# First feed-forward: POOL forms the second of two differences of the logits, DVE the first

## What was changed

POOL forms `MID` from the same operands, and DVE no longer does. DVE keeps `GAP`; the join is moved behind the normalisation of tile k+2 and the addition of the biases of tile k-1. On POOL, step k is now the power for tile k+2, `MID` of tile k, and the sum for tile k-2 (before: the power for k+3 and the sum for k). New waits: POOL's `MID` waits for all twelve steps of the network and for the join of the tile before; DVE's last step of the network waits for POOL's `MID` of the tile before; ScalarE, ahead of overwriting a tile's logits, waits for `GAP` as well as `MID`.

```diff
@@ on POOL @@
-                    root_pool(pool, S, 2)
-                    for k in range(TILES):
-                        if k + 3 < TILES:
-                            root_pool(pool, S, k + 3)
+                    def middle(k):
+                        pool.wait_ge(S["net"], 12 * k + 12)
+                        if k:
+                            pool.wait_ge(S["low"], 2 * k)
+                        pool.tensor_tensor(MID, L[k % 2], bc(half, E0), ALU.subtract).then_inc(S["mid"], 1)
+
+                    def summed(k):
                         pool.wait_ge(S["sc"], 4 * k + 4)
...
                         pool.tensor_tensor(t[:, 0, :], t[:, 0, :], t[:, 1, :], ALU.add).then_inc(S["sum"], 1)
+
+                    for k in range(TILES + 2):
+                        if k + 2 < TILES:
+                            root_pool(pool, S, k + 2)
+                        if k < TILES:
+                            middle(k)
+                        if k >= 2:
+                            summed(k - 2)
@@ on ScalarE @@
                         if k >= 2 and q == 0:
+                            act.wait_ge(S["gap"], k - 1)
                             act.wait_ge(S["mid"], k - 1)
@@ on DVE @@
                         net.need(n)
+                        if k:
+                            dve.wait_ge(S["mid"], k)
                         net.go(dve.tensor_scalar(half, both, 0.5, None, ALU.mult))
...
                         dve.tensor_tensor(GAP, l, bc(low1, E0), ALU.subtract).then_inc(S["gap"], 1)
-                        net.need(12)
-                        dve.tensor_tensor(MID, l, bc(half, E0), ALU.subtract).then_inc(S["mid"], 1)
+
+                    def joined(k):
                         dve.wait_ge(S["gap"], k + 1)
                         dve.wait_ge(S["mid"], k + 1)
...
                         if 1 <= k <= TILES:
                             biased(k - 1)
+                        if k < TILES:
+                            joined(k)
```

## The program it belongs to

```python
def _L0_ffn_ref(hidden_states, router_w, router_b, expert_w, expert_b):
    TOP_K = 2
    ...
    logits = (h @ router_w.T + router_b).reshape(T, O, E)
    probs = jax.nn.softmax(logits.astype(jnp.float32), axis=-1)
    w, sel = jax.lax.top_k(probs, TOP_K)
    w = w / jnp.sum(w, axis=-1, keepdims=True)
    ...
    c = jnp.zeros((T, E), dtype=h.dtype).at[t_idx, sel].add(w)
    expert_out = jnp.einsum('th,eoh->teo', h, expert_w) + expert_b[None, :, :]
    final = jnp.einsum('te,teo->to', c, expert_out)
```

## The kernel as it stood

| | before |
|---|---|
| median of 3 runs | 2024.77 us (2020.79 to 2026.5) |
| profiled execution, its own time | 2024.94 us |
| its span in the profile | 2023.1 us |
| busy over the span: PE, DVE, ACT, POOL | 87%, 60%, 41%, 41% |

### Its profile

The page is one execution under the profiler, slowest core; times in us unless marked ns, Lnnn a source line. Parts: engine busy times, 40 slices in busy tenths (PEclk is TensorE's granted clock), DMA queues, the critical chain, the costliest instruction groups (busy, mean ns, idle before and its releaser), DMA issues. The chain is left out here.

```text
span 2023.1 us, 32812 instructions
## 1 busy us (share of the span) xinstructions
PE 1767.1 (87%) x11917; PEld 1187.5 (59%) x11917; DVE 1206.0 (60%) x2483; ACT 838.7 (41%) x3225; POOL 828.6 (41%) x808
## 2 busy tenths in 40 slices
PE   5997999997899997666999999988999799994895
PEld 3663333333877774344888888865555466664672
DVE  5776999996166656995444444435642255556334
ACT  4773455453256654442444434442111156651340
POOL 4662466663164443554555555530000033330446
PEclk8998999998699997767999999996999889995897
DMA  5002000002010004000000000001000100004354
GB/s 235 2 1 74 0 1 0 0 0 74 17 30 1 1 1 157 1 1 1 2 2 2 2 2 2 2 15 51 1 0 0 25 1 1 1 1 181 109 132 130
DMA packets 20498, 63.68 MB, mean 31 GB/s; under 512 B 4180, under 2 KB 12636, under 8 KB 18004
## 3 DMA queue, kind: packets, MB, share of 16 engines
q1 hardware_dynamic: 15972, 49.66, 6.9%
q0 software_dynamic: 4368, 11.93, 2.4%
HBM read 51.21 MB, written 10.35 MB: 30 GB/s over the span
## 5 line engine op out<-in xcount | busy, mean ns | idle before, releaser
L573 ACT ACTIVATE prb<-ps,nmx 128x128 f32<-128x128 f32 x1024 | 361.3, 382 | 127.2 <-DVE nmx L532 126.9
L567 POOL TENSOR_TENSOR prb<-prb,rden 128x512 f32<-128x512 f32 x256 | 264.9, 1040 | 361.3 <-DVE rden L537 361.2
L573 ACT ACTIVATION_READ_ACCUMULATOR prb<-ps,nmx 128x1 f32 x1024 | 227.8, 222 | 0.0
L1384 POOL TENSOR_TENSOR arena<-arena 128x256 f32<-128x256 f32 x192 | 135.2, 729 | 183.9 <-DVE arena L1408 183.9
L541 DVE COPY prT<-ps 128x512 f32<-128x512 f32 x192 | 130.4, 679 | 113.2 <-PE ps L587 111.8
L532 DVE TENSOR_REDUCE nmx<-ps 128x4 f32<-128x512 f32 x256 | 169.7, 679 | 6.9 <-PE ps L1179 5.6
L587 PE MATMUL ps<-C,prb 128*128 128x128 f32 x768 | 123.5, 284 | 24.0 <-POOL prb L567 12.9
L889 PE MATMUL ps<-arena 128*128 128x512 f32 x256 | 129.0, 627 | 9.1 <-ACT arena L950 9.1
L897 PE MATMUL ps<-arena 128*128 128x512 f32 x256 | 129.0, 628 | 0.0
L2236 PE MATMUL ps<-arena 128*128 128x512 f32 x256 | 121.3, 619 | 4.7 <-DVE arena L2373 4.3
L1190 PE MATMUL ps<-arena,cT 128*128 128x256 f32 x512 | 124.0, 386 | 0.0
(11 more groups left out here) (363 smaller groups left out, 3629.9 us busy)
## 6 DMA issues: line engine op xcount, KB each, us to landing
y_rows<-prb SPq DMA_DIRECT2D x47, 128.0 KB, 1.7
arena<-in_ctx_pairs SPq DMA_DIRECT2D x4, 1024.0 KB, 7.9
arena<-in_w3gu SPq DMA_DIRECT2D x1, 4096.0 KB, 13.3
X<-in_x SPq DMA_DIRECT2D x1, 2048.0 KB, 8.6
arena<-in_w0r SPq DMA_DIRECT2D x1, 2048.0 KB
arena<-in_w0e SPq DMA_DIRECT2D x1, 2048.0 KB
arena<-in_w1o SPq DMA_DIRECT2D x1, 2048.0 KB, 9.6
arena<-in_w1q SPq DMA_DIRECT2D x1, 2048.0 KB, 7.9
```

The costliest lines, as they stand in the source:

```text
L567: pool.tensor_tensor(PR[k % 2][:, heads(b), :], PR[k % 2][:, heads(b), :], cols(rden[:, heads(b)], P), ALU.mult).then_inc(S["nrm"], 1)
L573: t = act.activation(PR[k % 2][:, h, :], ps[:, b, (h % 4) * P:(h % 4 + 1) * P], ACT.Exp, bias=nmx[:, h:h + 1], accum_out=sums[:, h:h + 1])
L1384: pool.tensor_tensor(qr[:, u, f, :, :], qc[:, u, f, :, :], qs[:, u, 1 - f, :, :], ALU.add).then_inc(S["qs"], 1)
```

## Timing with the edit

The edit cost 1.4% of the run time.

| | before | after |
|---|---|---|
| median | 2025.63 us (4 runs, 2020.79 to 2028.59) | 2053.93 us (4 runs, 2051.46 to 2061.56) |
| ratio after / before | | 1.0138, 95% interval 1.0112 to 1.0164 |
| span of the profiled execution | 2023.1 us | 2051.2 us |
| its own time | 2024.94 us | 2053.38 us |
| distance from `GAP` to `GAP` in the steady part | 19.04 us | 21.57 us |

The kernel became 28.3 us slower by the medians (2053.93 - 2025.63). In the kernel after, `GAP` is line 1055, `MID` line 861 (on POOL), the join line 1062, the bias addition line 1017, the addition of the summed outputs line 1022; POOL's sums are lines 866, 868 and 870.

A forecast was written before the change was run, and what follows sets the result against it. DVE was taken to set the pace; 1.8 to 2.6 us more per tile over some 15 intervals gave 27 to 39 us. Predicted 2058 us, range 2038 to 2076, slower by over 0.3% at 0.90.

The forecast's parts named there:

- DVE sets the pace with TensorE close behind: Steady part of the stage: DVE busy 18.73 of 19.04 us from tile to tile, TensorE 17.80 us.
- POOL's power ahead of `MID` waits for `GAP`: On POOL, the power for tile k+2 stands ahead of `MID`, waits for `GAP` to end, then adds 0.4 us.
- `MID` was estimated at 4.2 to 4.4 us on POOL: `MID`'s 2048 elements on POOL, estimated from about 2.2 us for a 1024-element sum.
- 0.2 us of handing over: After `GAP`, between POOL's power and `MID`: about 0.2 us, part of 7.2 us to the join's end.
- Two branches: Behind `GAP`: normalisation and bias addition both fill the wait, 1.8 us more per tile; POOL holds them out, 2.6 us.
- the join, 2.3 us behind `MID`: End of the chain after `GAP`: 2.3 us of join after `MID`, 7.2 us in all against 4.6 us before.
- POOL's sums go on costing DVE what they cost: POOL's sums on the changed kernel: their cost to DVE was claimed to stay as before.
- some 15 intervals between the tiles: Between tiles of the stage: 1.8 to 2.6 us more in each, 27 to 39 us over some 15 intervals.
- nothing else gains: Rest of the kernel: TensorE waits more, and no other part was expected to gain.
- The strongest way to the other side: POOL reads beside DVE; join ends unchanged or about 1 us earlier; 2010 to 2025 us, say 2015; faster at 0.06.

## Review

### Why the prediction was right, and where its steps missed

The kernel became slower, 2053.93 against 2025.63 us, and the main cause is this: POOL and DVE do not work on these operands in SBUF, the on-chip memory, at the same time, and POOL needs about twice DVE's time for the same difference. With an extra, unread 128 x 2048 difference on POOL, each tile took 23.25 us from `GAP` to `GAP` instead of 18.83 us; so POOL's difference costs DVE 4.4 us though nobody waits for it (0.62 us of them are a wait for POOL's sums, which come later by it). What the change took off DVE is 2.2 us. The balance, from the kernel with the new order but `MID` on DVE: 18.83 - 2.20 (`MID` off DVE, 409.55 to 411.75 being the step from one such operation to the next) + 4.42 (the same on POOL) + 0.44 (DVE's new idle time for POOL's power) = 21.49 us, and 21.57 us were measured, against 19.04 us before the change.

The Trainium skill's GPSIMD Engine Reference, section "3.1 Elementwise — side-by-side cycle accounting", gives 4497 ns on POOL and 2293 ns on DVE for a float32 `tensor_tensor` addition with N=2048; for the subtractions here, 2048 elements in each of 128 rows, this case's trace agrees with 4.50 and 2.28 us. The Trainium skill's SBUF — State Buffer, section "Who interferes with whom", says that of a DVE operation with two SBUF inputs and a GpSimd operation that reads SBUF, the second to issue blocks until the first is done; the trace agrees where `MID` was put ahead of POOL's power (`GAP` took 6.08 instead of 2.28 us).

Point by point:

- That DVE sets the pace with TensorE close behind held. TensorE's 17.80 us per tile never became the limit; in the slower kernel TensorE waits more, its mean granted clock over a tile fell from 1.00 to 0.92 (a part of it at 1.2 instead of 2.4 GHz, behind 1.51 us in which TensorE was idle). DVE and POOL still set the distance: both of DVE's waits in the tile, 0.44 and 0.62 us, end with POOL.
- That POOL's power ahead of `MID` waits for `GAP`, so that `MID` starts only after it, held: `GAP` ended at 400.68, `MID` started at 401.06.
- `MID` was estimated at 4.2 to 4.4 us on POOL, from half that size in 2.2 us, and put at 4.3 us behind 0.2 us of handing over. It took 4.50 us and started as the power ended (401.06), with no handing over; the two errors cancel.
- Two branches were given for DVE's two small operations behind `GAP`, the normalisation and the bias addition: 1.8 us more per tile if they fill the wait for `MID`, 2.6 us if POOL holds them out. It was the second, 2.53 us: the normalisation lasted 4.58 instead of 0.41 us. In that branch POOL holds out both; in fact it held the normalisation, and the bias addition only stood behind it in DVE's order: in the last tile, which has no normalisation ahead of it, the addition took its usual 0.42 us beside `MID`. Putting the addition ahead of the normalisation gained nothing (21.57 us again), since POOL's sums follow `MID` at once and the next DVE operation needs the last of them. The step that missed here is that the join, 2.3 us behind `MID`, would set the distance by its end; it took 5.24 us, in turns with POOL's sums, and it is the end of the sums that DVE waits for.
- That POOL's sums go on costing DVE what they cost held in size, not in place. Before, they stretched three operations of the network by 3.4 us (2.45 + 1.38 + 0.83 against 0.42 each). After, they stretch the join by 2.88 us and make the addition behind it wait for 0.62 us: 3.5 us.
- The forecast took that loss for each of some 15 intervals between the tiles, 27 to 39 us in all, and said that nothing else gains. That was too simple, and that the sum came out is partly luck. Fourteen of the fifteen intervals grew by 1.9 to 2.6 us, 12 of them by 2.5 (the first by 2.36 us), but the second shrank by 5.33 us (22.96 to 17.63): before, DVE idled 3.79 us in it for logits that weren't there yet, and POOL's first sums fell into it. That gain comes with the new order: with `MID` on DVE and all else new, the second interval took 16.32 us. So the fifteen together cost 29.3 us. The last tile, whose join waits 4.13 us for `MID`, added 3.1 us up to the next attention's first scores.
- Handing `MID` to POOL, without what the new order gives back, costs more than the comparison of before and after shows. Against the kernel with the new order but `MID` on DVE, the kernel after takes 2.74 us more per tile (21.57 - 18.83) and reaches the next attention's first scores 41.2 us later in the profiles (576.8 against 535.6); by the medians it is 32.1 us slower (2053.93 against 2021.86).
- With 1.1 us by which the first `GAP` already came later, after an attention whose code is the same, the program was 33.6 us late at the next attention, and 34.4 us at the end of the third feed-forward (1617.7 against 1583.3). Of these, 6.8 us were given back at the start of the last attention, in the profiled executions. Over the first 40 us there TensorE had 0.57 of full clock in the profile before and 0.79 in the one after. The code is the same in both. The profile with the new order and `MID` on DVE has 0.57 there as well, and so has the one with the unread difference, which reached that stage last of all (1661.8 us); with `MID` ahead of the power, and with the bias addition first, it is 0.79. What decides this is not shown. The timed runs show no clock by stage, so how much of it is in the 28.3 us stays open; that the forecast of 2058 us came within 5 us of the measured 2053.93 us may be luck of this kind.

The wait for logits, in DVE's timeline of the kernel before:

```profile
216.16 1.23 DVE L1016 TENSOR_TENSOR arena<-prb 128x1024 f32<-128x1024 f32 x1 [3.79 <-ACT prb L956]
```

The other two steps of the network that POOL's sums stretched in the steady tile before, behind the one of 2.45 us:

```profile
414.83 1.38 DVE L1031 TENSOR_TENSOR arena<-arena 128x256 f32<-128x256 f32 x1
416.24 0.83 DVE L1033 TENSOR_TENSOR arena<-arena 128x256 f32<-128x256 f32 x1
```

The last tile in the kernel after, DVE and then POOL: the join waits 4.13 us for a `MID` that was issued beside `GAP` and held by it for about 2 us.

```profile
504.18 2.28 DVE L1055 TENSOR_TENSOR arena<-prT,arena 128x2048 f32<-128x2048 f32 x1
506.38 0.42 DVE L1017 TENSOR_TENSOR X<-ps,X 128x256 f32<-128x256 f32 x1
510.93 5.49 DVE L1062 SCALAR_TENSOR_TENSOR arena<-arena 128x1024 f32<-128x1024 f32 x2 [4.13 <-POOL arena L861]
```

```profile
504.35 6.48 POOL L861 TENSOR_TENSOR arena<-prT,arena 128x2048 f32<-128x2048 f32 x1 [7.60 <-DVE arena L1049]
```

The start of the last attention in the stretches of 40 us, first before, then after (columns: length in us, busy time of PE, PEld, DVE, ACT and POOL, TensorE's granted clock, DMA share, GB/s):

```profile
1600.00:1640.00 40.00, 29.44 (x128) 19.33 (x129) 11.94 (x33) 11.47 (x49) 8.81 (x10) 0.57 0.15 32
```

```profile
1634.50:1674.50 40.00, 28.84 (x178) 19.36 (x179) 16.33 (x43) 17.03 (x76) 10.86 (x12) 0.79 0.13 32
```

The strongest way to the other side, POOL reading beside DVE, is ruled out for these operations by the unread difference and by `MID` ahead of the power. That the reordering itself cost time is ruled out as well: with `MID` back on DVE and all else new, the kernel took 2021.86 us against 2025.22 us (ratio 0.9977, interval 0.9948 to 1.0005).

### What to carry to other kernels

Before an operation on SBUF operands is moved from DVE to POOL, look in the trace for POOL operations that end only when a DVE operation does, or DVE operations that are several times longer than others of their shape: there the two take turns, and the work moved costs DVE its whole length on POOL, here 4.4 us for 2.2 us saved. POOL's busy share, 41% here, says nothing of that. What did run beside POOL can be read from the same rows, by shape and operand. Moving such an operation gains only if the next step waits for it; here the next step waited for POOL's last sum.

### What the runs showed of the hardware that was not expected

- POOL did not hold out all DVE operations. Where `MID` was put ahead of POOL's power, the aggregation of the statistics (0.18 us) and an operation on one column (0.15 us) took their usual time beside it, and so did the statistics of a tile (128 x 256, 0.42 us), which had begun 0.17 us before `MID`. In the last tile of the kernel after, the bias addition with one operand in PSUM did so too (0.42 us from 506.38, while `MID` ran to 510.83). The normalisation, one SBUF tensor with two values per row, was held (4.58 instead of 0.41 us), and so were the operations with two SBUF tensors.
- In the kernel before, DVE operations that follow one another without a pause kept POOL out as a whole. POOL's sum was ready at 406.97 us, when the first operation of DVE's network had just begun (406.88), and came in at about 412.2 us (an estimate: its end, 414.52, less the 2.34 us that such a sum takes where DVE is idle, at 498.24), when the eighth was ending (412.31) and DVE first paused for a result of its own. The Trainium skill's SBUF — State Buffer, section "Who interferes with whom", lets the first to issue go first; here seven DVE operations issued after POOL's went ahead of it, and the measurement decides.

```profile
406.88 1.22 DVE L1016 TENSOR_TENSOR arena<-prb 128x1024 f32<-128x1024 f32 x1
...
411.63 0.68 DVE L1027 TENSOR_TENSOR arena<-arena 128x512 f32<-128x512 f32 x1
```
